# Softmax denominators summed on GpSimd instead of TensorE, and the key and value loads moved to ScalarE's DMA queue

## Chip, cores and metric

One Trainium2 chip, 8 cores, each running the same program on its own part of the data. The metric is the device time of one execution in microseconds, taken on the slowest core. The cores exchange nothing; each writes its own part of the output.

## The reference, cut to what matters

The whole is one layer of four blocks on `x` of shape (2, 4096, 4096): full attention, a feed-forward matmul with LoRA, a convolution with block-local attention, and the feed-forward again. The change lies in the first block:

```python
x = x + attn_a(layernorm(x))            # 32 heads of 128, 8 key/value heads
#   q = rope(xn @ wq + bq); k = rope(xn @ wk + bk); v = xn @ wv + bv
#   scores = einsum("bqhd,bkhd->bhqk", q, k) / sqrt(128)
#   probs  = softmax(scores)            # over 4096 keys, no mask
#   out    = einsum("bhqk,bkhd->bqhd", probs, v)
x = x + ffn(layernorm(x))               # x @ kernel + bias + LoRA terms
x = x + attn_b(layernorm(x))            # convolution, attention in blocks of 128
x = x + ffn(layernorm(x))
```

## The kernel before, in words

Each core takes one batch and 1024 of its 4096 tokens, with one more token at either side for the convolution (1026 in all). It computes keys and values of all 4096 tokens by itself. The stages stand one after another: `p0` (layer norm, K, V and Q, written to DRAM as `kT_s`, `v_s`, `qT_s`), `build_lora` (the gated sum of the LoRA matrices, on VectorE), `p1` (the attention), `ffn`, `p3` (convolution and block attention), `ffn` again. Between most of them all engines wait for everything; between `build_lora` and `p1` there is no such barrier.

There is no scheduler. Every engine runs its instructions in the order in which the Python code calls `op` and `dma`. A call returns a token, and `after=[...]` turns tokens into semaphore waits in front of the new instruction (L60 to L99). All work of an engine carries one counter (`T` TensorE, `V` VectorE, `S` ScalarE, `G` GpSimd), so an instruction that waits is waited for by all that is queued behind it on its engine, and an engine's DMA issues stand in the same queue as its computing.

`p1` (L674) loops over 8 key/value heads `j`, 4 query heads `u` for each, and 3 query tiles `qt` of 342 tokens: 96 tiles. A tile runs over the 4096 keys in 16 steps `pr` of two 128-key chunks:

- TensorE: two matmuls `ps_s` <- `kjb`, `qhb` (L767), scores transposed, keys on the partitions.
- ScalarE: one `Exp` over both chunks, `pb` <- `ps_s` (L793), 128x684, into one of two `pb` buffers. Before it may overwrite a buffer, the reader of two steps earlier must be done.
- TensorE, one step behind: `ps_pv` += `vjb` x `pb` (L750) and `ps_dn` += ones x `pb` (L753), for each chunk. `ps_dn` is the softmax denominator; the all-ones stationary sums over the 128 keys on the partitions and spreads the sum over all partitions.
- After step 15: ScalarE takes `dnl_sb` = Ln(`ps_dn`) (L807) and `rc_sb` = Exp(-`dnl_sb`) (L812), VectorE multiplies `tt_sb` = `ps_pv` * `rc_sb` (L815) and adds the input, `xoc` (L820), and SyncE stores it to `xh` (L829).

SyncE's queue holds, in this order: the load of the query head `qhb` (L728), then for each tile the load `x0c` (L739) and the store. So the query load of a head stands behind the last store of the head before. GpSimd's queue holds in this stage only the loads of `kjb` (L715) and `vjb` (L719), 1 MB each, for key/value head `j`; they wait for the end of head `j - 2`. Ahead of them in that queue stand the loads and copies of `build_lora` (L1043, L1046, L1089, L1096, L1101). The first score matmul also waits for a token that `build_lora` leaves, the matmul into `ps_g` (L1031), since `ps_g`'s PSUM is used again.

Of the kernel before, what the change touches and what calls it, by code (L numbers as in the profile page):

```python
# [9 lines left out]
F32 = mybir.dt.float32  # L10
BF16 = mybir.dt.bfloat16
AF = mybir.ActivationFunctionType
OP = mybir.AluOpType
# [34 lines left out]
class KB:  # L48
# [625 lines left out]
    def p1(self):  # L674
        p = self
        guard = getattr(self, "t_psg_guard", None)
        QT = 342
        st1 = ExitStack()
        kjb = [self.sb(st1, f"kjb{k}", [128, SEQ], BF16) for k in range(2)]
        vjb = [self.sb(st1, f"vjb{k}", [128, NCH, DH], BF16) for k in range(2)]  # L680
        qhb = [self.sb(st1, f"qhb{k}", [128, TE], BF16) for k in range(2)]
        pb = [self.sb(st1, f"pb{k}", [128, 2 * QT], BF16) for k in range(2)]
        dnl_sb = self.sb(st1, "dnl_sb", [128, QT], F32)
        rc_sb = self.sb(st1, "rc_sb", [128, QT], F32)
# [5 lines left out]
        ps_dn = self.ps(st1, "ps_dn", [128, QT])  # L690

        kv = ["kv0", "kv1"]
        qr = ["qr0", "qr1"]
        xr = ["xr0", "xr1", "xr2"]
        stq = ["st0", "st1", "st2"]
        t_kvld = {}
# [3 lines left out]
        t_exp = {}  # L700
        t_pvdn = {}
        t_upd = {}
        t_updL = []
        t_stmL = []
        t_rc1p = None
        t_rc2p = None
        t_t1p = None
        t_uprev = None
        t_t1prev = [None, None]
        ti_g = 0  # L710

        for j in range(KVH):
            jp = j % 2
            a = [t_jdone[j - 2]] if j >= 2 else []
            p.dma("gpsimd", kv[jp], lambda g, j=j, jp=jp: g.dma_start(  # L715
                out=kjb[jp][:], in_=self.kT_s[j], max_dma_last_dim=8192),
                after=a)
            t_kvld[j] = p.dma("gpsimd", kv[jp], lambda g, j=j, jp=jp:
                              g.dma_start(out=vjb[jp][:],  # L719
# [3 lines left out]
            for u in range(4):  # L723
                qh = 4 * j + u
                qp = qh % 2
                a = [t_qdone[qh - 2]] if qh >= 2 else []
# [3 lines left out]
                for qt in range(3):  # L730
                    c0 = qt * QT
                    xp = ti_g % 2
                    pvp = ti_g % 2
                    ps_pv = ps_pv_b[pvp]
                    a = []
# [6 lines left out]

                    def mk_pvdn(pr, jp, ps_pv=ps_pv):
                        def pvdn(t, jp=jp, pr=pr, sp=pr % 2):
                            first = (pr == 0)
                            last = None
                            for h2 in range(2):
                                kc = pr * 2 + h2
                                lst = (pr == 15) and h2 == 1
                                t.matmul(ps_pv[:], vjb[jp][:, kc, :],  # L750
                                         pb[sp][:, h2 * QT:(h2 + 1) * QT],
                                         start=(first and h2 == 0), stop=lst)
                                last = t.matmul(ps_dn[:], self.ones_mat[:],  # L753
                                                pb[sp][:, h2 * QT:(h2 + 1) * QT],
                                                start=(first and h2 == 0),
                                                stop=lst)
                            return last
                        return pvdn

                    for pr in range(16):  # L760
                        sp = pr % 2
# [11 lines left out]
                        a = [t_kvld[j], t_qld[qh]]  # L773
# [5 lines left out]
                        if pr >= 1:  # L779
                            a = [t_exp[1 - sp]]  # L780
                            if pr == 1:
                                if t_t1prev[pvp] is not None:
                                    a.append(t_t1prev[pvp])
                                if t_rc1p:
                                    a.append(t_rc1p)
                            t_pvdn[1 - sp] = p.op("tensor",
                                                  mk_pvdn(pr - 1, jp),
                                                  after=a)
                        a = [t_smm]
                        if sp in t_pvdn:  # L790
                            a.append(t_pvdn[sp])
                        t_exp[sp] = p.op("scalar", lambda sc, sp=sp, qh=qh:
# [5 lines left out]
                                                 a=2)[:, :, 0:QT],  # L798
                                             AF.Exp, scale=ISQD,
                                             bias=self.negM[:, qh:qh + 1]),  # L800
                                         after=a)
                    t_pvdn[1] = p.op("tensor", mk_pvdn(15, jp),
                                     after=[t_exp[1]])
                    a = [t_pvdn[1]]
                    if t_rc2p:
                        a.append(t_rc2p)
                    t_rc1p = p.op("scalar", lambda sc: sc.activation(  # L807
                        dnl_sb[:], ps_dn[:], AF.Ln), after=a)
                    a = [t_rc1p]
                    if t_t1p:  # L810
# [5 lines left out]
                                                 rc_sb[:], op=OP.mult),  # L816
                                 after=[t_rc2p, t_pvdn[1]] +
                                       ([t_uprev] if t_uprev else []))
# [192 lines left out]
    def build_lora(self):  # L1011
# [9 lines left out]
               for k in range(2)]  # L1021
# [8 lines left out]
                   self.tok("V")])  # L1030
        self.t_psg_guard = t_gb  # L1031
        t_gbe = p.op("vector", lambda v: v.tensor_copy(g3bc[:], ps_g[:]),
                     after=[t_gb])
        lr = ["lr0", "lr1"]
        t_ld = {}
# [623 lines left out]
```

How the kernel before makes its waits and increments, by code:

```python
            def w(e, sem=sem, v=v):  # L75
                e.wait_ge(sem, v)
# [9 lines left out]
        def run(e, fn=fn, sem=sem):  # L86
            fn(e).then_inc(sem, 1)
# [9 lines left out]
        def run(e, fn=fn, sem=sem):  # L97
            fn(e).then_inc(sem, 16)
```

## Time and profile before

| what | value |
|---|---|
| median of 3 runs | 9974.55 us |
| lowest and highest run | 9769.35 and 10168.95 us |
| the profiled execution | 9737.62 us |
| its span, slowest core (core 3) | 9736.1 us |
| spans of the 8 cores | 9533.0 to 9736.1 us |
| granted TensorE clock of the cores | 0.802 to 0.815 of full |

The span is the time from the first to the last instruction of the slowest core, 1.5 us short of the execution's own time. A profile is of one execution, here one that was 2.4% shorter than the median run. Positions in the trace are given in us from the span's start.

### The profile page before, as it was taken

To read this page: it belongs to the slowest core of one execution; us is meant where nothing else is said; L and a number is where in the kernel's file an instruction comes from. 1 tells how busy PE (TensorE), PEld (TensorE's weight loads), DVE (VectorE), ACT (ScalarE), POOL (GpSimd) and SP (SyncE) were. 2 spreads that over 40 slices of the span, in tenths; PEclk is the share of its full clock that TensorE was granted. 3 is DMA by queue.
4 is the path that set the end of the run, shared out by engine and by line. 5 is a ranking of instruction groups with operands and counts; after the bars stand their busy time and mean duration, and the time that the engine had idled before them with its cause. 6 is when DMAs were issued, how large, how long until landed. Compare 5 with 4: busy or idle time off the path is not lost.

```text
span 9736.1 us, 83985 instructions; the slowest of 8 cores (9533.0 to 9736.1 us)
## 1 busy us (share of the span) xinstructions
PE 6080.2 (62%) x29918; PEld 2739.9 (28%) x29918; DVE 1560.4 (16%) x2704; ACT 1920.6 (20%) x2263; POOL 236.4 (2%) x319
## 2 busy tenths in 40 slices
PE   2545545776883667777777246662699984432299
PEld 1212212332331333333333122221344432100144
DVE  2343341000225100000000320003100003000401
ACT  0111110000110566666666100001000012000100
POOL 0000000000000000000000000000000000000000
PEclk8766667888896889889899667776899995655699
DMA  6325324223443311111111435554244430444265
GB/s 93 61 50 85 65 50 86 64 64 94 88 88 71 43 30 29 27 30 29 28 21 21 37 47 75 73 74 44 50 76 78 74 61 3 61 61 65 26 140 137
DMA packets 408795, 583.91 MB, mean 60 GB/s; under 512 B 84884, under 2 KB 265236, under 8 KB 407382
## 3 DMA queue, kind: packets, MB, share of 16 engines
q0 software_dynamic: 174576, 296.01, 21.1%
q1 hardware_dynamic: 233830, 282.52, 13.2%
q8 instruction: 267, 4.37, 0.2%
q14 instruction: 122, 1.00, 0.0%
HBM read 696.59 MB, written 125.91 MB: 84 GB/s over the span
## 4 chain that ended last, share of the span: by engine, by line
PE 45%; DMA 22%; DVE 12%; ACT 11%; issue 5%; SPq 2%; another core or an unknown queue 2%; DVEq 1%; ACTq 0%; POOL 0%; POOLq 0%
PE ps_c L1195 10%; DMA x1c<-xh 8%; DMA x2c<-xh 6%; ACT pb L793 5%; PE ps_q L587 5%; PE ps_f L961 5%; PE ps_k L515 5%; PE ps_pv L750 4%; DVE lntmp L320 4%; PE ps_k L417 3%; PE ps_dn L753 3%; PE ps_s L767 3%; DMA qhb<-qT_s 2%; DMA ksw<-kf 2%; DVE lnst L323 2%
## 5 line engine op out<-in xcount | busy, mean ns | idle before, releaser
L793 ACT ACTIVATE pb<-ps_s,negM 128x684 bf16<-128x684 f32 x1536 | 1265.1, 830 | 874.0 <-PE ps_s L767 846.5
L961 PE MATMUL ps_f<-lnx,fw 128*128 128x512 bf16 (+1 forms) x5120 | 1007.1, 352 | 361.1 <-DVE xoc L997 333.3
L750 PE MATMUL ps_pv<-pb,vjb 128*128 128x342 bf16 x3072 | 949.7, 317 | 261.0 <-ACT pb L793 141.5
L767 PE MATMUL ps_s<-qhb,kjb 128*128 128x342 bf16 x3072 | 718.1, 322 | 497.2 <-DMA qhb<-qT_s 320.2
L1195 PE MATMUL ps_c<-ln,cwb 128*128 128x512 bf16 x4608 | 998.9, 379 | 26.9 <-DMA cwb<-conv_pk 26.9
L753 PE MATMUL ps_dn<-pb,ones_mat 128*128 128x342 bf16 x3072 | 952.0, 317 | 0.0
L417 PE MATMUL ps_k<-lnst,wres 128*128 128x512 bf16 x2048 | 553.8, 439 | 428.3 <-DVE lnst L323 425.3
L961 PEld LDWEIGHTS ps_f<-lnx,fw 128*128 128x128 bf16 x5120 | 432.5, 100 | 897.3 <-issue 478.8
L277 PE MATMUL ps_stat<-xb,ones_col 128*1 128x256 bf16 (+2 forms) x704 | 149.9, 390 | 806.4 <-ACT lnx L271 386.3
L1195 PEld LDWEIGHTS ps_c<-ln,cwb 128*128 128x128 bf16 x4608 | 446.5, 97 | 578.9 <-issue 30.7
L587 PE MATMUL ps_q<-lnown,wqcb 128*128 128x512 bf16 (+1 forms) x3072 | 522.9, 326 | 53.3 <-DMA bq_sb<-bq_r 47.5
L750 PEld LDWEIGHTS ps_pv<-pb,vjb 128*128 128x128 bf16 x3072 | 303.9, 99 | 737.7 <-issue 642.3
L767 PEld LDWEIGHTS ps_s<-qhb,kjb 128*128 128x128 bf16 x3072 | 301.1, 99 | 679.9 <-issue 516.6
L1517 PE MATMUL ps_c<-o1x,wsm 128*128 128x512 bf16 x512 | 223.1, 615 | 422.2 <-DVE xoc L1529 410.9
L515 PE MATMUL ps_k<-wres,lnst 128*128 128x512 bf16 x2048 | 469.2, 389 | 0.0
L417 PEld LDWEIGHTS ps_k<-lnst,wres 128*128 128x128 bf16 x2048 | 219.1, 109 | 760.6 <-issue 683.4
L815 DVE TENSOR_TENSOR tt_sb<-ps_pv,rc_sb 128x342 f32<-128x342 f32 x96 | 49.4, 515 | 2068.6 <-ACT rc_sb L812 2068.6
L320 DVE TENSOR_TENSOR lntmp<-xb,m_bc 128x256 f32<-128x256 bf16 (+2 forms) x704 | 350.8, 498 | 74.9 <-DVE rstd_bc L311 4.0
L587 PEld LDWEIGHTS ps_q<-lnown,wqcb 128*128 128x128 bf16 x3072 | 238.4, 100 | 339.0 <-issue 124.5
L753 PEld LDWEIGHTS ps_dn<-pb,ones_mat 128*128 128x128 bf16 x3072 | 305.8, 100 | 93.3
L277 PEld LDWEIGHTS ps_stat<-xb,ones_col 128*1 128x1 bf16 x704 | 69.1, 104 | 889.1 <-issue 856.7
L997 DVE SCALAR_TENSOR_TENSOR xoc<-ps_f,fb,x1c 128x512 f32<-128x512 f32 x160 | 103.1, 645 | 1319.8 <-DMA x1c<-xh 1201.1
(170 smaller groups left out, 3129.5 us busy)
## 6 DMA issues: line engine op xcount, KB each, us to landing
cwb<-conv_pk POOLq DMA_DIRECT2D x72, 1024.0 KB, 7.7
fw<-fker_pk POOLq DMA_DIRECT2D x64, 1024.0 KB, 9.7
xb<-xkv POOLq DMA_DIRECT2D x8, 4096.0 KB, 56.7
ln_cache<-lnst SPq DMA_DIRECT2D x8, 4096.0 KB, 41.8
lnst<-ln_cache SPq DMA_DIRECT2D x8, 4096.0 KB, 17.7
wqcb<-wq_pk POOLq DMA_DIRECT2D x32, 1024.0 KB, 11.1
x1c<-xh SPq DMA_DIRECT2D x128, 256.0 KB, 7.9
xh<-xoc SPq DMA_DIRECT2D x128, 256.0 KB, 8.2
```

The source lines that it names most:

```text
L277: t.matmul(ps_stat[0:1, 0:wt], self.ones_col[:], msh[:, kc, mso:mso + wt], start=(kc == 0), stop=(kc == NCH - 1))
L320: ta = p.op("vector", lambda v, kc=kc: v.tensor_tensor(self.lntmp[:, 0:wt], src[:, kc, soff:soff + wt], self.m_bc[:, 0:wt], op=OP.subtract ...
L417: t.matmul(ps_k[kp][:], wres[:, kc, ko * DH:(ko + 1) * DH], lnst[:, kc, :], start=(kc == 0), stop=(kc == NCH - 1))
L515: [t.matmul(ps_k[kp][:], lbuf[:, kc, pc * 128:(pc + 1) * 128], wres[:, kc, hf * 512:(hf + 1) * 512], start=False, stop=(kc == NCH - 1)) fo ...
L587: t.matmul(ps_q[qp][:, c0:c0 + wt], wqcb[qp][:, kc, :], lnown[:, kc, c0:c0 + wt], start=(kc == 0), stop=(kc == NCH - 1))
L750: t.matmul(ps_pv[:], vjb[jp][:, kc, :], pb[sp][:, h2 * QT:(h2 + 1) * QT], start=(first and h2 == 0), stop=lst)
L753: last = t.matmul(ps_dn[:], self.ones_mat[:], pb[sp][:, h2 * QT:(h2 + 1) * QT], start=(first and h2 == 0), stop=lst)
L767: last = t.matmul(ps_s[sp][:, h2 * 512:h2 * 512 + QT], kjb[jp][:, kc * 128:(kc + 1) * 128], qhb[qp][:, c0:c0 + QT], start=True, stop=True)
L793: sc.activation(pb[sp][:].rearrange("p (a b) -> p a b", a=2), ps_s[sp][:].rearrange("p (a b) -> p a b", a=2)[:, :, 0:QT], AF.Exp, scale=IS ...
L961: t.matmul(ps_f[fp][:, 0:wt], wcb[dp][:, kc, :], lnx[:, kc, c0:c0 + wt], start=(kc == 0), stop=False)
L1195: last = t.matmul(ps_c[fp][:], cwb[opr][:, kc, :], ln3[:, kc, qt * ST + tap:qt * ST + tap + ST], start=(tap == 0 and kc == 0), stop=(tap = ...
L1517: last = t.matmul(ps_c[fp][:], wsm3[dp][:, kc, :], o1x[:, kc, qt * ST:(qt + 1) * ST], start=(kc == 0), stop=(kc == WCH - 1))
```

## The change

Four things are done in `p1` and one in `build_lora`.

1. The matmuls of the denominator (L753) go. In their place GpSimd keeps a float32 accumulator `gacc` (128x342, two buffers by tile): in step 0 it adds the two halves of `pb` into it, in steps 1 to 15 it adds each half in an instruction of its own. The second waits for the first, and the first for the last of the step before.
2. The `Exp` that overwrites a `pb` buffer waits for the adds on it too.
3. After the last step one float32 matmul `ps_dn` <- `ones_mf`, `gacc` sums over the partitions. It stands on TensorE behind the last `ps_pv` matmuls and ahead of the next tile's scores.
4. The loads of `kjb` and `vjb` are issued by ScalarE.
5. The token that `build_lora` leaves is that of the copy out of `ps_g` instead of the matmul into it.

```diff
+        t_omf = p.op("vector", lambda v: v.memset(ones_mf[:], 1.0))
...
-            p.dma("gpsimd", kv[jp], lambda g, j=j, jp=jp: g.dma_start(
+            p.dma("scalar", kv[jp], lambda g, j=j, jp=jp: g.dma_start(
...
-            t_kvld[j] = p.dma("gpsimd", kv[jp], lambda g, j=j, jp=jp:
+            t_kvld[j] = p.dma("scalar", kv[jp], lambda g, j=j, jp=jp:
...
-                                last = t.matmul(ps_dn[:], self.ones_mat[:],
-                                                pb[sp][:, h2 * QT:(h2 + 1) * QT],
-                                                start=(first and h2 == 0),
-                                                stop=lst)
...
+                        if sp in t_ga:
+                            a.append(t_ga[sp])
                         t_exp[sp] = p.op("scalar", lambda sc, sp=sp, qh=qh:
...
+                        if pr == 0:
+                            a = [t_exp[sp]]
+                            if t_dnm[gp] is not None:
+                                a.append(t_dnm[gp])
+                            t_ga[sp] = p.op("gpsimd",
+                                lambda g, sp=sp, gp=gp: g.tensor_tensor(
+                                    gacc[gp][:], pb[sp][:, 0:QT],
+                                    pb[sp][:, QT:2 * QT], op=OP.add),
+                                after=a)
+                        else:
+                            t_ga1 = p.op("gpsimd",
+                                lambda g, sp=sp, gp=gp: g.tensor_tensor(
+                                    gacc[gp][:], gacc[gp][:],
+                                    pb[sp][:, 0:QT], op=OP.add),
+                                after=[t_exp[sp], t_ga[1 - sp]])
+                            t_ga[sp] = p.op("gpsimd",
+                                lambda g, sp=sp, gp=gp: g.tensor_tensor(
+                                    gacc[gp][:], gacc[gp][:],
+                                    pb[sp][:, QT:2 * QT], op=OP.add),
+                                after=[t_ga1])
+                    t_pv[1] = p.op("tensor", mk_pv(15, jp), after=[t_exp[1]])
+                    a = [t_ga[1], t_omf]
+                    if t_rc1p:
+                        a.append(t_rc1p)
+                    t_dnm[gp] = p.op("tensor", lambda t, gp=gp: t.matmul(
+                        ps_dn[:], ones_mf[:], gacc[gp][:], start=True,
+                        stop=True), after=a)
+                    a = [t_dnm[gp]]
...
-        self.t_psg_guard = t_gb
+
         t_gbe = p.op("vector", lambda v: v.tensor_copy(g3bc[:], ps_g[:]),
                      after=[t_gb])
+        self.t_psg_guard = t_gbe
```

In the rows of order below, `[waits ...]` names semaphores: `T`, `V`, `S`, `G` are the counters of TensorE, VectorE, ScalarE and GpSimd, `kv0` and `qr0` those of the key/value and query loads. Line numbers are those of the changed kernel where it is named. GpSimd's queue from the end of `build_lora` into `p1`, before:

```order
L1096 DMA b_catR<-bacc 32x1024 [waits V] x4
L1101 DMA b_catR<-b_sh 32x2x2048
L715 DMA kjb<-kT_s 128x4096
L719 DMA vjb<-v_s 128x32x128
...
L715 DMA kjb<-kT_s 128x4096 [waits T]
```

and the same place in the changed kernel, with the first adds of the first tile:

```order
L1123 DMA b_catR<-bacc 32x1024 [waits V] x4
L1128 DMA b_catR<-b_sh 32x2x2048
L808 TENSOR_TENSOR gacc<-pb 128x342 [waits S]
L814 TENSOR_TENSOR gacc<-gacc,pb 128x342 [waits S,G]
L819 TENSOR_TENSOR gacc<-gacc,pb 128x342 [waits G]
```

The loads have left this queue, and 31 adds for each tile stand in it, every one but a tile's first behind a wait for GpSimd's own counter.

TensorE at the boundary of two tiles, before: the last matmuls of one tile and the first of the next.

```order
L753 MATMUL ps_dn<-pb,ones_mat 128x342
L767 MATMUL ps_s<-qhb,kjb 128x342 [waits kv0,qr0,S]
L767 MATMUL ps_s<-qhb,kjb 128x342
...
L750 MATMUL ps_pv<-pb,vjb 128x342 [waits S]
L753 MATMUL ps_dn<-pb,ones_mat 128x342
```

The same place in the changed kernel:

```order
L756 MATMUL ps_pv<-pb,vjb 128x342 [waits S]
L756 MATMUL ps_pv<-pb,vjb 128x342
L827 MATMUL ps_dn<-gacc,ones_mf 128x342 [waits G,V]
L770 MATMUL ps_s<-qhb,kjb 128x342 [waits kv0,qr0,S]
L770 MATMUL ps_s<-qhb,kjb 128x342
```

The next tile's scores now stand behind a matmul that waits for GpSimd's last add.

ScalarE where a key/value head ends and the next begins, in the changed kernel (before, the two DMA rows are not there and the `Exp` rows wait for `T` alone):

```order
L833 ACTIVATE dnl_sb<-ps_dn 128x342 [waits T,S]
L838 ACTIVATE rc_sb<-dnl_sb 128x342 [waits S,V]
L720 DMA kjb<-kT_s 128x4096 [waits T]
L724 DMA vjb<-v_s 128x32x128
L794 ACTIVATE pb<-ps_s,negM 128x684 [waits T,G] x16
```

The loads for head `j` stand behind every `Exp` of head `j - 1`.

## Rows read from the trace of the kernel before

**Rows 1.** The page, part 1: busy time, share of the span and instructions by engine.

```profile
PE 6080.2 (62%) x29918; PEld 2739.9 (28%) x29918; DVE 1560.4 (16%) x2704; ACT 1920.6 (20%) x2263; POOL 236.4 (2%) x319
```

**Rows 2.** Busy time by stretch: the attention stage, then one tile in it.

```profile
core 3: us, PE busy (x) PEld busy (x) DVE busy (x) ACT busy (x) POOL busy (x), PEclk, DMA share, GB/s
3217.00:5375.00 2158.00, 1573.83 (x9215) 821.25 (x9212) 99.00 (x192) 1349.79 (x1728) 13.45 (x12) 0.90 0.16 26
3237.10:3255.60 18.50, 15.43 (x96) 8.28 (x96) 1.03 (x2) 14.05 (x19) 0.00 (x0) 1.00 0.11 20
```

**Rows 3.** ScalarE's timeline over the end of a tile and of a head.

```profile
3251.88 1.71 ACT L793 ACTIVATE pb<-ps_s,negM 128x684 bf16<-128x684 f32 x2 [0.40 <-PE ps_s L767]
3254.62 0.46 ACT L807 ACTIVATE dnl_sb<-ps_dn 128x342 f32<-128x342 f32 x1 [1.04 <-PE ps_dn L753]
3255.22 0.49 ACT L812 ACTIVATE rc_sb<-dnl_sb 128x342 f32<-128x342 f32 x1
3255.62 1.53 ACT L793 ACTIVATE pb<-ps_s,negM 128x684 bf16<-128x684 f32 x2
...
3273.19 0.46 ACT L807 ACTIVATE dnl_sb<-ps_dn 128x342 f32<-128x342 f32 x1 [1.04 <-PE ps_dn L753]
3273.80 0.49 ACT L812 ACTIVATE rc_sb<-dnl_sb 128x342 f32<-128x342 f32 x1
3284.58 1.55 ACT L793 ACTIVATE pb<-ps_s,negM 128x684 bf16<-128x684 f32 x2 [10.29 <-PE ps_s L767]
```

**Rows 4.** Groups by line and shape: the stage's matmuls and its Exp.

```profile
L793 ACT ACTIVATE pb<-ps_s,negM 128x684 bf16<-128x684 f32 x1536 | 1265.1, 830 | 874.0 <-PE ps_s L767 846.5
L753 PE MATMUL ps_dn<-pb,ones_mat 128*128 128x342 bf16 x3072 | 952.0, 317 | 0.0
L750 PE MATMUL ps_pv<-pb,vjb 128*128 128x342 bf16 x3072 | 949.7, 317 | 261.0 <-ACT pb L793 141.5 <-DVE tt_sb L815 103.4
```

**Rows 5.** TensorE and ScalarE within a tile, timeline.

```profile
3358.91 1.70 ACT L793 ACTIVATE pb<-ps_s,negM 128x684 bf16<-128x684 f32 x2 [0.73 <-PE ps_s L767]
...
3360.18 0.31 PE L750 MATMUL ps_pv<-pb,vjb 128*128 128x342 bf16 x1
3360.32 0.31 PE L753 MATMUL ps_dn<-pb,ones_mat 128*128 128x342 bf16 x1
...
3360.76 0.31 PE L750 MATMUL ps_pv<-pb,vjb 128*128 128x342 bf16 x1
```

**Rows 6.** Groups: VectorE's two-operand work, float32, at 342 and at 1026.

```profile
L820 DVE TENSOR_TENSOR xoc<-tt_sb,x0c 128x342 f32<-128x342 f32 x96 | 49.6, 516 | 23.0 <-DVE tt_sb L815 23.0
L643 DVE TENSOR_TENSOR qbf<-qf,qsw 128x1026 bf16<-128x1026 f32 x32 | 39.3, 1229 | 5.6 <-DVE qsw L637 5.2
```

**Rows 7.** Groups: float32 matmuls and their weight load.

```profile
L306 PE MATMUL ps_bcr<-varrow,ones_row 1*128 1x512 f32 x16 | 15.3, 1056 | 0.0
L306 PEld LDWEIGHTS ps_bcr<-varrow,ones_row 1*128 1x128 f32 x44 | 12.3, 285 | 9.0 <-issue 7.5
L306 PE MATMUL ps_bcr<-varrow,ones_row 1*128 1x256 f32 x24 | 9.9, 502 | 0.0
```

**Rows 8.** VectorE's timeline at the end of a tile.

```profile
3255.95 0.52 DVE L815 TENSOR_TENSOR tt_sb<-ps_pv,rc_sb 128x342 f32<-128x342 f32 x1 [17.33 <-ACT rc_sb L812]
3256.64 0.52 DVE L820 TENSOR_TENSOR xoc<-tt_sb,x0c 128x342 f32<-128x342 f32 x1 [0.17 <-DVE tt_sb L815]
```

**Rows 9.** Waits of the attention stage.

```profile
PE ps_s L767 <- DMA qhb<-qT_s: 320.2, 31, 15.7
PE ps_s L767 <- DMA vjb<-v_s: 177.0, 1, 177.0
```

**Rows 10.** GpSimd's timeline at the end of build_lora.

```profile
3196.26 0.56 POOL L1101 DMA_DIRECT2D b_catR<-b_sh  x1
3196.79 0.61 POOL L715 DMA_DIRECT2D kjb<-kT_s  x1
3207.27 1.73 POOL L719 DMA_DIRECT2D vjb<-v_s  x1 [9.88 <-issue]
```

**Rows 11.** DMA issues: KB each, median us from issue to landing.

```profile
qhb<-qT_s SPq DMA_DIRECT2D x32, 256.5 KB, 5.6
vjb<-v_s POOLq DMA_DIRECT2D x8, 1024.0 KB, 11.8
```

**Rows 12.** The chain that ended last: a key/value head's first query load, then another.

```profile
3485.20 9.63 DMA qhb<-qT_s
3554.45 4.63 DMA qhb<-qT_s
```

More of the change, by code:

```diff
@@ L682, in p1 @@
         pb = [self.sb(st1, f"pb{k}", [128, 2 * QT], BF16) for k in range(2)]
+        gacc = [self.sb(st1, f"gacc{k}", [128, QT], F32) for k in range(2)]
+        ones_mf = self.sb(st1, "ones_mf", [128, 128], F32)
         dnl_sb = self.sb(st1, "dnl_sb", [128, QT], F32)
@@ L700, in p1 @@
         t_exp = {}
-        t_pvdn = {}
+        t_pv = {}
+        t_ga = {}
         t_upd = {}
@@ L704, in p1 @@
         t_stmL = []
+        t_dnm = [None, None]
         t_rc1p = None
@@ L733, in p1 @@
                     pvp = ti_g % 2
+                    gp = ti_g % 2
                     ps_pv = ps_pv_b[pvp]
@@ L741, in p1, with mk_pv, pv @@
                         in_=self.i["xown"][:, qh, c0:c0 + QT]), after=a)
-                    def mk_pvdn(pr, jp, ps_pv=ps_pv):
-                        def pvdn(t, jp=jp, pr=pr, sp=pr % 2):
+                    def mk_pv(pr, jp, ps_pv=ps_pv):
+                        def pv(t, jp=jp, pr=pr, sp=pr % 2):
                             first = (pr == 0)
@@ L749, in pvdn @@
                                 lst = (pr == 15) and h2 == 1
-                                t.matmul(ps_pv[:], vjb[jp][:, kc, :],
-                                         pb[sp][:, h2 * QT:(h2 + 1) * QT],
-                                         start=(first and h2 == 0), stop=lst)
-                                last = t.matmul(ps_dn[:], self.ones_mat[:],
-                                                pb[sp][:, h2 * QT:(h2 + 1) * QT],
-                                                start=(first and h2 == 0),
-                                                stop=lst)
+                                last = t.matmul(
+                                    ps_pv[:], vjb[jp][:, kc, :],
+                                    pb[sp][:, h2 * QT:(h2 + 1) * QT],
+                                    start=(first and h2 == 0), stop=lst)
                             return last
-                        return pvdn
+                        return pv
                     for pr in range(16):
@@ L780, in p1 @@
                             a = [t_exp[1 - sp]]
[L781 to L788, printed above, removed]
+                            if pr == 1 and t_t1prev[pvp] is not None:
+                                a.append(t_t1prev[pvp])
+                            t_pv[1 - sp] = p.op("tensor", mk_pv(pr - 1, jp),
+                                                after=a)
                         a = [t_smm]
-                        if sp in t_pvdn:
-                            a.append(t_pvdn[sp])
+                        if sp in t_pv:
+                            a.append(t_pv[sp])
+                        if sp in t_ga:
+                            a.append(t_ga[sp])
                         t_exp[sp] = p.op("scalar", lambda sc, sp=sp, qh=qh:
@@ L801, in p1 @@
                                          after=a)
-                    t_pvdn[1] = p.op("tensor", mk_pvdn(15, jp),
-                                     after=[t_exp[1]])
-                    a = [t_pvdn[1]]
+                        if pr == 0:
[6 more added lines that the diff above has]
+                                    pb[sp][:, QT:2 * QT], op=OP.add),
+                                after=a)
+                        else:
[17 more added lines that the diff above has]
+                    a = [t_dnm[gp]]
                     if t_rc2p:
@@ L816, in p1 @@
                                                  rc_sb[:], op=OP.mult),
-                                 after=[t_rc2p, t_pvdn[1]] +
+                                 after=[t_rc2p, t_pv[1]] +
                                        ([t_uprev] if t_uprev else []))
```

## Prediction

> **What bounds the kernel now.** I read the page first: TensorE is busy 62% of the span and GpSimd 2% [rows 1], so on an average GpSimd looks free. An average over stages doesn't price this change. The view by stretch does: the attention runs from 3217 to 5375, 2158 us, with TensorE busy 1574, ScalarE 1350 and GpSimd 13 [rows 2]. In one undisturbed tile of 18.5 us TensorE is busy 15.4 at the full clock (2.4 GHz, granted 1.00) and ScalarE 14.1. The reader is to see two engines close to each other, so that lightening one can gain only what lies between them.
>
> ScalarE's timeline gives the period: from Ln to Ln 3273.19 - 3254.62 = 18.57 us a tile [rows 3]. Two steps take 2.11 us there, of which the two Exps are 1.71 and 0.40 is idle. Within a step TensorE starts a matmul every 0.145 us (3360.18 to 3360.32 [rows 5]); six make 0.87 us, one Exp 0.83 [rows 4]. At the end of a head ScalarE sits idle 10.3 us [rows 3], and the waits say for what: TensorE waits 320.2 us in 31 times for the query load [rows 9]. 96 x 18.57 + 320 = 2103 of the 2158; the rest is TensorE coming back from an idle stretch.
>
> **What it removes.** 32 of 96 matmuls a tile, 0.29 us a step. Without them TensorE needs 4 x 0.145 = 0.58 us a step and ScalarE's 0.855 (1.71 for two) would set the pace: 16 x (1.055 - 0.855) = 3.2 us a tile, 307 us in all. This is the most the idea holds, and only if the adds hide under 0.855 us a step.
>
> **What it adds: 31 dependent adds a tile on GpSimd.** The trace of before has no two-operand work on GpSimd, so I bound one add by other engines' rows. Below: VectorE does a float32 operation of two operands and the same 342 elements in 0.516 us [rows 6]. Above: the same kind over 1026 elements, three times as many, takes 1.229 [rows 6]. Outside of these it would have to beat the fastest row of such work, or be slower an element than any row of this size. Between them I take 0.83, the ScalarE row of 684 elements a partition [rows 4]: an add reads 2 x 342 = 684, and an engine that takes in one element at a time needs about that row's time. Each add waits for the one before it through a semaphore. What that costs on one engine: VectorE 23.0 / 96 = 0.24 us between L815 and L820 [rows 6], ScalarE 3255.22 - 3254.62 - 0.46 = 0.14 [rows 3]; I take the middle, 0.19. An add thus comes every 0.83 + 0.19 = 1.02 us, between 0.516 + 0.24 = 0.76 and 1.229 + 0.24 = 1.47.
>
> A step has two of them, 2.04 us against 1.055 now. The Exp of step n waits for the adds of step n - 2, takes 0.83 and ends while the adds of n - 1 run (2.04), so from a tile's first step on GpSimd never waits: TensorE (0.58, or 1.14 at half clock) and ScalarE (0.83) are hidden under it. The adds of a tile take 31 x 1.02 = 31.6 us.
>
> **The boundary between tiles.** The summing matmul waits for the last add, and the next tile's scores are queued behind it, so nothing of this is hidden: last add to matmul 0.15 (an Exp that ends at 3358.91 + 1.70 = 3360.61 lets a matmul start at 3360.76 [rows 5]); the float32 matmul with its weight load 1.3, from 1.056 for 512 columns and 0.285 for the load [rows 7], taken high since 342 columns at that rate are 0.7, and TensorE comes to it half idle (ends 0.8 and 1.5); to Ln 0.13; from the start of Ln to the end of the first Exp of the next tile 1.7 (3255.62 + 0.77 - 3254.62, half of the pair's 1.53 [rows 3]); to GpSimd 0.15. Together 3.4 us. A tile takes 31.6 + 3.4 = 35.0 us, 96 of them 3360.
>
> GpSimd may also meet VectorE here. The trace has `xoc`, 0.516 us with both operands in SBUF, start at 3256.64 [rows 8], and the first Exp of the next tile ends at 3256.4: just when the first add would start. The Trainium skill ("SBUF", Who interferes with whom) says that a VectorE instruction with two SBUF inputs contends with a GpSimd instruction that reads SBUF. No run here shows it yet; the rows would price it at 96 x 0.516 = 50 us at most. I leave it at nothing in the sum and inside the range.
>
> **Heads.** At 31 head ends the query load is still behind the last store in SyncE's queue, and GpSimd has nothing to do meanwhile: 320 us stay [rows 9].
>
> **Keys and values.** On GpSimd's queue they were issued a whole head ahead. On ScalarE they stand behind the last Ln and Exp of the head before, seven times exposed. They start some 2 us ahead of the query load (which waits for VectorE's two operations and the store) and need about 12 [rows 11] plus an issue of 1; the query load took 9.6 where it shared the queues with such a prefetch, and 4.6 without [rows 12]. So at those seven ends the values land last, by some 3 us (0 to 8, the upper if the loads slow each other): 7 x 3 = 21 us, at most 60. ScalarE does nothing else then.
>
> **The start.** ScalarE's queue is empty in `build_lora`, so the first loads go out about 170 us earlier and the 177 us wait for `vjb` [rows 9] goes. But GpSimd's queue is in order, and the adds stand behind `build_lora`'s DMAs, the last at 3196.26 + 0.56 [rows 10]. The third Exp waits for the first adds, so all but two steps of the first tile wait until 3197. The gain is 3217 - 3197 = 20 us, not 177. The other guard token, the `ones_mf` memset and the last barrier with `G` cost nothing: all lie under that wait, or a microsecond.
>
> **Sum.** 3197 + 3360 + 320 + 21 = 6898 for the end of the stage, against 5375: +1523 us. What follows has no edit. 9737.6 + 1523 = 11,261 for an execution like the profiled one. That one lies below all three runs (9769 to 10,169) and 237 under the median; I add 90 for that: **11,350 us**. Add intervals of 0.9 to 1.15 us give this case its own range, 11,000 to 11,740.
>
> **Rivals.** (a) *GpSimd keeps up with VectorE*: an add every 0.76, tile 23.4 + 3.4 = 26.8, stage end 3197 + 2573 + 341 = 6111, +736, with the same 90 10,560. For it: same shape, same kind of instruction. Against: a different engine, for which nothing in the trace speaks. (b) *GpSimd at half VectorE's speed*: 2 x 0.516 + 0.24 = 1.27, tile 39.4 + 3.4 = 42.8, stage end 7647, +2272, 12,100. For it: an engine that fetches its two operands one after the other needs VectorE's time twice, and GpSimd's own rows, all DMA issues, don't speak against that. The Trainium skill ("GPSIMD Engine Reference", Performance versus the Vector engine) gives 1.96 times VectorE's time for such an add on 2048 elements, which is this rival. The same section's 2.6 cycles an element at 1.2 GHz would be 0.74 us for 342, an estimate, which with 0.19 between adds makes 0.93 and nearly my forecast. No run here shows either. (c) *As slow as the 1026-element row*: 1.47, tile 49.0, stage end 8242, 12,700. (d) *Not slower*: the adds hide under ScalarE. It decides at one number: the stage breaks even when 96 x (31i + 3.4) + 341 + 3197 = 5375, i = 0.51 us between adds, waits included. If i is 0.3, ScalarE sets the pace: 15 x 0.855 + 0.6 + 3.4 = 16.8 us a tile, 96 x 1.77 = 170 less, 20 less at the start, 21 more for the loads: 9738 - 169 = 9569 and, with the 90, 9660, within 2%. For it: 1.7 us of idle GpSimd a step. Against: VectorE's 0.516 for the operation alone is already over the limit.
>
> **Chances.** Forecast 0.55, (a) 0.13, (b) 0.21, (c) 0.08, (d) 0.03. The range 10,650 to 12,150 holds the forecast, (b) and the upper part of (a), and leaves out (c), (d) and the rest of (a), some 0.2. Two per cent is about what a measurement of this kernel can tell from no change: only (d) is there, so faster 0.01, same 0.02, slower 0.97.
>
> **What would show it.** Of after: GpSimd busy over nine tenths within a tile; adds starting every 1.02 us; Ln to Ln 35 us; ScalarE's Exp waiting for GpSimd instead of TensorE; TensorE busy under a third of the stage and part of it at the lower clock; some 12 to 14 us before the first matmul of a key/value head; first add at 3197. An interval at or under 0.51, or adds of one step that overlap, would make the prediction wrong; an interval of 0.8 or 1.3 leaves the mechanism and moves the size.

## The result, and the profile after

The changed kernel takes 11,201.66 us (median of 10 runs, 11,025.36 to 11,356.28) where the kernel before, beside it, takes 9903.71 (10 runs). The ratio is 1.143, 95% interval 1.134 to 1.153: slower, as forecast, and 148 us under the forecast of 11,350. In many executions of any version the cores of one die or of both run some per cent longer at a lower granted clock; the ratios leave such executions out, the medians do not, and three versions in the table below, marked *, ran in no other way. The stages that the change doesn't touch took 7350 to 7760 us on the slowest cores of the 13 profiled executions, so what follows is measured on the attention stage: from the end of `build_lora`'s last DMA issue to the issue of the last store of `p1`. Over cores 0, 1, 3 and 6 it took 2146 to 2178 us before and 3496 to 3509 after, some 1340 more: the size of the whole result, which is 1298 between the medians.

Page of after, parts 1, 2 and 4. Part 2 cuts the span in 40 slices, in tenths:

```profile
PE 6785.1 (60%) x27038; PEld 2625.1 (23%) x27038; DVE 1594.5 (14%) x2705; ACT 1924.0 (17%) x2271; POOL 2631.2 (23%) x3279
...
POOL 0000000000057666767667650000000000000000
PEclk8677778888755555555555556666668887565589
...
PE 34%; POOL 22%; DMA 18%; DVE 10%; issue 6%; ACT 5%; SPq 2%; another core or an unknown queue 1%; POOLq 1%; DVEq 0%; ACTq 0%
POOL gacc L814 11%; PE ps_c L1222 11%; POOL gacc L819 10%; DMA x1c<-xh 8%; PE ps_q L587 5%; PE ps_k L515 4%; DMA x2c<-xh 4%; PE ps_f L987 4%; DVE lntmp L320 3%; PE ps_k L417 3%; DVE lnst L323 2%; PE ps_dn L827 1%; PE ps_stat L277 1%; DMA lnst<-ln_cache 1%
```

GpSimd went from 2% busy [rows 1] to 23%, the whole rise in the attention, and the two lines of its adds (L814, L819) are 21% of the chain that ended last. The stage by itself, and its waits, on core 1:

```profile
3151.00:6660.00 3509.00, 2019.07 (x6324) 641.92 (x6324) 132.39 (x192) 1350.69 (x1733) 2412.67 (x2977) 0.55 0.08 17
```

```profile
ACT pb L794 <- POOL gacc L819: 1269.3, 1228, 1.4
...
POOL gacc L808 <- ACT pb L794: 672.4, 95, 18.6
...
PE ps_s L770 <- DMA qhb<-qT_s: 204.7, 24, 10.8
...
PE ps_s L770 <- DMA vjb<-v_s: 94.6, 7, 14.9
```

The columns of the first are those of [rows 2]; a wait shows us in total, times, and the longest. ScalarE's work is the same 1350 us; the Exp now waits 1269 us for GpSimd's adds, 1228 times, where it waited for scores before [rows 4]. TensorE is busy 2019 us with two thirds of its matmuls, because its granted clock fell from 0.90 [rows 2] to 0.55, most of the stage at the lower of its two levels (1.2 GHz). GpSimd waits only for the first Exp of each tile. Its own timeline shows the pace:

```profile
3211.62 0.79 POOL L819 TENSOR_TENSOR gacc<-gacc,pb 128x342 f32<-128x342 f32 x1
3212.55 0.83 POOL L814 TENSOR_TENSOR gacc<-gacc,pb 128x342 f32<-128x342 f32 x1
3213.53 0.79 POOL L819 TENSOR_TENSOR gacc<-gacc,pb 128x342 f32<-128x342 f32 x1
3218.32 0.77 POOL L808 TENSOR_TENSOR gacc<-pb 128x342 f32<-128x342 bf16 x1 [4.01 <-ACT pb L794]
...
3247.28 0.79 POOL L819 TENSOR_TENSOR gacc<-gacc,pb 128x342 f32<-128x342 f32 x1
3261.73 0.77 POOL L808 TENSOR_TENSOR gacc<-pb 128x342 f32<-128x342 bf16 x1 [13.66 <-ACT pb L794]
```

A pair of adds takes 3213.53 - 3211.62 = 1.91 us, 0.953 each from start to start. Between tiles GpSimd is idle 4.0 us, at the head end shown 13.7 (13.4 in the mean of 31: 17.3 at the 7 where a key/value head ends too, 12.3 at the other 24). What lies in the 4.0 us, in the timeline of all engines:

```profile
3214.67 1.48 PE L827 MATMUL ps_dn<-gacc,ones_mf 128*128 128x342 f32 x2 [2.37 <-POOL gacc L819]
3215.38 0.15 PEld L770 LDWEIGHTS ps_s<-qhb,kjb 128*128 128x128 bf16 x1 [0.23 <-issue]
3215.95 1.35 PE L770 MATMUL ps_s<-qhb,kjb 128*128 128x342 bf16 x4
...
3216.30 0.46 ACT L833 ACTIVATE dnl_sb<-ps_dn 128x342 f32<-128x342 f32 x1 [4.88 <-PE ps_dn L827]
3216.91 0.49 ACT L838 ACTIVATE rc_sb<-dnl_sb 128x342 f32<-128x342 f32 x1
3217.30 1.54 ACT L794 ACTIVATE pb<-ps_s,negM 128x684 bf16<-128x684 f32 x2
...
3218.33 1.14 DVE L846 TENSOR_TENSOR xoc<-tt_sb,x0c 128x342 f32<-128x342 f32 x1 [0.17 <-DVE tt_sb L841]
```

The last add ends at 3214.32, the float32 matmul shows as two records until 3216.15, then come Ln, the reciprocal and the first Exp of the next tile, until about 3218.1. From Ln to Ln a tile inside a head takes 33.5 us, 18.57 before [rows 3]:

```profile
3293.09 0.46 ACT L833 ACTIVATE dnl_sb<-ps_dn 128x342 f32<-128x342 f32 x1 [4.88 <-PE ps_dn L827]
...
3326.59 0.46 ACT L833 ACTIVATE dnl_sb<-ps_dn 128x342 f32<-128x342 f32 x1 [4.87 <-PE ps_dn L827]
```

### The profile page after: what moved, and what is told of

Its sections match the earlier page's. It is cut to its first block, busy times and chain, and to the rows that moved or that the text cites. A ratio compares the mean times of both kernels' runs of the same rounds, so it can differ in the third digit from the quotient of the medians.

```text
span 11237.8 us, 87556 instructions; the slowest of 8 cores (11046.5 to 11237.8 us)
## 1 busy us (share of the span) xinstructions
PE 6785.1 (60%) x27038; PEld 2625.1 (23%) x27038; DVE 1594.5 (14%) x2705; ACT 1924.0 (17%) x2271; POOL 2631.2 (23%) x3279
## 4 chain that ended last, share of the span: by engine, by line
PE 34%; POOL 22%; DMA 18%; DVE 10%; issue 6%; ACT 5%; SPq 2%; another core or an unknown queue 1%; POOLq 1%; DVEq 0%; ACTq 0%
POOL gacc L814 11%; PE ps_c L1222 11%; POOL gacc L819 10%; DMA x1c<-xh 8%; PE ps_q L587 5%; PE ps_k L515 4%; DMA x2c<-xh 4%; PE ps_f L987 4%; DVE lntmp L320 3%; PE ps_k L417 3%; DVE lnst L323 2%; PE ps_dn L827 1%; PE ps_stat L277 1%; DMA lnst<-ln_cache 1%
## 5 line engine op out<-in xcount | busy, mean ns | idle before, releaser
L756 PE MATMUL ps_pv<-pb,vjb 128*128 128x342 bf16 x3072 | 1069.9, 449 | 1105.6 <-ACT pb L794 1037.4
L987 PE MATMUL ps_f<-lnx,fw 128*128 128x512 bf16 (+1 forms) x5120 | 1089.8, 372 | 363.3 <-DVE xoc L1023 338.7
L770 PE MATMUL ps_s<-qhb,kjb 128*128 128x342 bf16 x3072 | 1103.4, 466 | 311.7 <-DMA qhb<-qT_s 204.7
L814 POOL TENSOR_TENSOR gacc<-gacc,pb 128x342 f32<-128x342 f32 x1440 | 1201.1, 834 | 209.9 <-POOL gacc L819 4.8
L1222 PE MATMUL ps_c<-ln,cwb 128*128 128x512 bf16 x4608 | 1210.6, 436 | 26.9 <-DMA cwb<-conv_pk 26.9
L819 POOL TENSOR_TENSOR gacc<-gacc,pb 128x342 f32<-128x342 f32 x1440 | 1136.8, 789 | 209.5 <-POOL gacc L814 4.8
L756 PEld LDWEIGHTS ps_pv<-pb,vjb 128*128 128x128 bf16 x3072 | 224.0, 106 | 1927.3 <-issue 1901.5
L1222 PEld LDWEIGHTS ps_c<-ln,cwb 128*128 128x128 bf16 x4608 | 499.7, 108 | 737.3 <-issue 729.8
L770 PEld LDWEIGHTS ps_s<-qhb,kjb 128*128 128x128 bf16 x3072 | 371.3, 126 | 811.9 <-issue 659.2
L969 POOL DMA_DIRECT2D fw<-fker_pk x64 | 45.0, 703 | 1600.3 <-PE ps_f L1009 930.9
L1213 POOL DMA_DIRECT2D cwb<-conv_pk x72 | 50.6, 702 | 1211.7 <-PE ps_c L1222 1118.1
```

Source lines behind the costliest of these rows:

```text
L756: last = t.matmul(ps_pv[:], vjb[jp][:, kc, :], pb[sp][:, h2 * QT:(h2 + 1) * QT], start=(first and h2 == 0), stop=lst)
L770: last = t.matmul(ps_s[sp][:, h2 * 512:h2 * 512 + QT], kjb[jp][:, kc * 128:(kc + 1) * 128], qhb[qp][:, c0:c0 + QT], start=True, stop=True)
L814: lambda g, sp=sp, gp=gp: g.tensor_tensor(gacc[gp][:], gacc[gp][:], pb[sp][:, 0:QT], op=OP.add),
L819: lambda g, sp=sp, gp=gp: g.tensor_tensor(gacc[gp][:], gacc[gp][:], pb[sp][:, QT:2 * QT], op=OP.add),
L987: t.matmul(ps_f[fp][:, 0:wt], wcb[dp][:, kc, :], lnx[:, kc, c0:c0 + wt], start=(kc == 0), stop=False)
L1222: last = t.matmul(ps_c[fp][:], cwb[opr][:, kc, :], ln3[:, kc, qt * ST + tap:qt * ST + tap + ST], start=(tap == 0 and kc == 0), stop=(tap = ...
```

## The experiments

Stage times are those of cores 0, 1, 3 and 6 of the profiled execution, measured as above. The whole time beside them is a median of only 2 to 7 runs for every version but before and after, so the stage decides.

| run | stage, us | whole, us |
|---|---|---|
| before | 2146 to 2178 | 9904 |
| after | 3496 to 3509 | 11,202 |
| adds on VectorE | 2516 to 2525 | 10,192 |
| half of the adds | 2187 to 2200 | 9761 |
| before, loads on ScalarE | 2084 to 2089 | 9665 |
| after, loads one head ahead | 3474 to 3479 | 10,971 |
| two chains of adds | 3053 to 3057 | 10,756 |
| one wide add a step | 3177 to 3178 | 10,895 |
| after, all loads ahead | 3228 to 3230 | 10,996* |
| bf16 summing matmul | 3396 to 3410 | 11,147 |
| removed matmuls put back | 3505 to 3510 | 11,304* |
| before, all loads ahead | 1759 to 1762 | 9220 |
| that, half of the sums on VectorE | 1799 to 1805 (core 6: 1901) | 9661* |

**The adds on VectorE.**

```diff
-                            t_ga[sp] = p.op("gpsimd",
+                            t_ga[sp] = p.op("vector",
...
-                            t_ga1 = p.op("gpsimd",
+                            t_ga1 = p.op("vector",
```

> The 31 adds of a tile run on VectorE instead of GpSimd, all else as in the changed kernel. Theory A (the chain of dependent adds sets the tile): VectorE's rows give 0.52 us for such an operation and 0.17 to 0.24 between two dependent ones, so an add every 0.69 to 0.76 us against 0.95 measured on GpSimd. A tile loses 31 x 0.2 to 0.26 = 6 to 8 us, 96 of them 580 to 770; time near 10,500 (ratio to before 1.05 to 1.09). Rival B (what costs is TensorE at its lower clock, 1.2 GHz): TensorE's work is the same and so is the time, within 1%.

Measured: stage 2516 to 2525, 980 less than after; 10,192 us as a whole. VectorE's timeline at a tile's end:

```profile
3377.62 0.52 DVE L814 TENSOR_TENSOR gacc<-gacc,pb 128x342 f32<-128x342 f32 x1
3378.24 0.52 DVE L819 TENSOR_TENSOR gacc<-gacc,pb 128x342 f32<-128x342 f32 x1
3381.97 0.52 DVE L841 TENSOR_TENSOR tt_sb<-ps_pv,rc_sb 128x342 f32<-128x342 f32 x1 [3.21 <-ACT rc_sb L838]
```

An add every 0.62 us: 31 x (0.953 - 0.62) = 10.3 us a tile, 990 in all, the whole difference. The direction was A's; its size was past what I gave, since I had put 0.17 to 0.24 between two dependent operations and it is 0.10. B falls: the matmuls are the same. Even here the kernel is slower than before.

**Half of the adds.**

```diff
-                            t_ga[sp] = p.op("gpsimd",
-                                lambda g, sp=sp, gp=gp: g.tensor_tensor(
-                                    gacc[gp][:], gacc[gp][:],
-                                    pb[sp][:, QT:2 * QT], op=OP.add),
-                                after=[t_ga1])
+                            t_ga[sp] = t_ga1
```

> From step 1 on only the first half of pb is added, 16 adds a tile instead of 31; the denominators leave out 15 of 32 chunks. Theory A: the chain shrinks to 16 x 0.95 = 15.2 us, under 16 Exps at 0.855; with the boundary of 4.2 us a tile takes 19.4, or 16 x 1.14 + 4.2 = 22.5 if TensorE stays at 1.2 GHz with four matmuls a step. So 11 to 14 us a tile less, 1080 to 1380 in all, time 9,850 to 10,150. Rival B (lower clock alone): no change. Rival C (the boundary costs most): less than 300 us gained.

Measured: stage 2187 to 2200, 1310 less, in the range given; 9761 us, a little below it. With one add a step, each behind the last, a step takes 0.98 us, where 0.953 was put. TensorE came back to a granted clock of 0.83 without any change to its own work: its low clock in the changed kernel followed from waiting.

**The removed matmuls put back**, beside the adds, into a PSUM tile that nobody reads.

```diff
+                                last = t.matmul(
+                                    ps_du[:], self.ones_mat[:],
+                                    pb[sp][:, h2 * QT:(h2 + 1) * QT],
+                                    start=(first and h2 == 0), stop=lst)
```

> The changed kernel with the 32 removed matmuls of a tile put back (into a PSUM tile that nobody reads), beside the adds. Rival B (TensorE's fall to 1.2 GHz carries part of the loss): with more to do TensorE is granted a higher clock (0.55 of full now), and the stage gets 50 to 100 us shorter through a shorter float32 matmul and first scores at each tile's boundary. Theory A: TensorE has room for six matmuls a step in 1.91 us at either clock (0.87 or 1.71), so the stage stays within 1% or gains no more than those 100 us: what was removed from TensorE is worth nothing here.

Measured: stage 3505 to 3510, against 3496 to 3509. TensorE's stretch:

```profile
3300.00:6600.00 3300.00, 1832.68 (x8829) 882.65 (x8828) 124.22 (x180) 1267.77 (x1629) 2264.37 (x2794) 0.83 0.08 17
```

The granted clock is 0.83 instead of 0.55 and the stage is the same. This is the plainest answer to both: with GpSimd's chain in place TensorE's lower clock costs nothing, and the 3072 matmuls that were taken away are worth nothing. B's 50 to 100 us at the boundary did not come either.

**Two chains.** The halves of `pb` go into an accumulator each, and a second float32 matmul joins them.

```diff
-                                    gacc[gp][:], gacc[gp][:],
+                                    gacc2[0][gp][:], gacc2[0][gp][:],
                                     pb[sp][:, 0:QT], op=OP.add),
-                                after=[t_exp[sp], t_ga[1 - sp]])
+                                after=[t_exp[sp], t_ch[0]])
...
-                                after=[t_ga1])
+                                after=[t_ch[1]])
```

> The changed kernel with two accumulators, one for each half of pb: 30 adds a tile instead of 31, each waiting for the add two before it instead of the last one, and a second float32 matmul at the end. If the wait between dependent adds is what lies between their spans (0.95 from start to start, 0.81 of span), the interval falls to about 0.83: 30 x 0.83 + 4.2 + 1 to 1.7 for the second matmul = 30.1 to 30.8 us a tile, the stage (3500 us from the end of build_lora to the last store) 280 to 350 us shorter. Rival: the gap is GpSimd's own and no wait; the interval stays, one add less, one matmul more: the stage stays within 100 us of 3500.

Measured: stage 3053 to 3057, 445 less, more than forecast. GpSimd's timeline:

```profile
3399.34 0.83 POOL L816 TENSOR_TENSOR gacc<-gacc,pb 128x342 f32<-128x342 f32 x1
3400.13 0.79 POOL L821 TENSOR_TENSOR gacc<-gacc,pb 128x342 f32<-128x342 f32 x1
3400.88 0.83 POOL L816 TENSOR_TENSOR gacc<-gacc,pb 128x342 f32<-128x342 f32 x1
```

A pair takes 1.54 us, 0.77 an add, less than the span of either: independent adds overlap a little, dependent ones don't. The dependency is worth 0.953 - 0.77 = 0.18 us an add, about a fifth of the interval. The stage agrees: 30 x 0.77, 0.7 of waiting for the second Exp of a tile and 5.2 idle at the boundary, where there are now two summing matmuls, make 29.0 us a tile against 33.5.

**One wide add a step.**

```diff
-                                    gacc[gp][:], gacc[gp][:],
-                                    pb[sp][:, 0:QT], op=OP.add),
+                                    gacc[gp][:], gacc[gp][:],
+                                    pb[sp][:], op=OP.add),
```

> The changed kernel with one add over both halves of pb (684 elements) a step instead of two over 342, a copy in the first step, two float32 matmuls at the end. Same number of elements. If an add is nearly all elements (0.06 us fixed, 0.75 for 342), a step takes 1.5 + 0.06 + 0.14 = 1.70 against 1.91: 16 steps and a boundary of 5.5 make 32 us a tile, the stage 100 to 180 us shorter. If it is mostly a fixed cost (0.4 or more of 0.81), a step takes 1.36 or less and the stage is over 400 us shorter.

Measured: stage 3177 to 3178, 325 less, between the two cases. GpSimd's timeline has 13 of them in one row:

```profile
3404.04 21.05 POOL L813 TENSOR_TENSOR gacc<-gacc,pb 128x684 f32<-128x684 f32 x13
```

21.05 / 13 = 1.62 us for 684 elements against 0.953 for 342: (1.62 - 0.953) / 342 = 1.95 ns an element, and 0.29 us for everything else, the wait included. Seven tenths of an interval are elements. So an add over 342 costs more in its fixed part than my first case said (0.20) and far less than the second.

**The loads.** In the kernel before, only the key and value loads go to ScalarE's queue, with the later guard token:

```diff
-            p.dma("gpsimd", kv[jp], lambda g, j=j, jp=jp: g.dma_start(
+            p.dma("scalar", kv[jp], lambda g, j=j, jp=jp: g.dma_start(
...
-        self.t_psg_guard = t_gb
...
+        self.t_psg_guard = t_gbe
```

> The kernel before with only the key and value loads on ScalarE's queue and the later guard token; denominators on TensorE as before. Theory A: seven head ends lose 3 to 8 us each (20 to 56), the first two tiles run beside build_lora and gain 60 to 70; together -50 to 0, no measurable change. Rival D (a good part of the loss is the loads losing their prefetch): 100 us or more slower, and at each key/value head's start TensorE waits over 25 us.

Measured: stage 2084 to 2089, 60 to 90 less; the whole 9665 against 9895, ratio 0.985 with an interval of 0.949 to 1.021. The whole time alone leaves this open, the stage does not: no loss, so D falls. ScalarE's timeline shows where the start ends:

```profile
3022.21 0.46 ACT L807 ACTIVATE dnl_sb<-ps_dn 128x342 f32<-128x342 f32 x1 [1.04 <-PE ps_dn L753]
3123.39 0.49 ACT L812 ACTIVATE rc_sb<-dnl_sb 128x342 f32<-128x342 f32 x1 [100.72 <-DVE tt_sb L815]
```

Without adds on GpSimd two tiles run beside `build_lora`, and the second then waits 101 us for `tt_sb`, which stands on VectorE behind the LoRA sums. The start gave what was expected: the second query head begins 65 to 69 us earlier after `build_lora`'s last issue. What did not come is the loss of 20 to 56 us at the head ends. On core 1:

```profile
PE ps_s L767 <- DMA qhb<-qT_s: 208.7, 24, 10.9
...
PE ps_s L767 <- DMA vjb<-v_s: 86.3, 7, 12.7
```

Together 295 us; over cores 0, 1, 3 and 6 these waits are 287 to 296, and before they were 282 to 320. At the seven key/value ends TensorE had waited 12 to 13 us in the mean already, for a query load that shared the queues with the prefetch; now it waits about as long for the values.

**After, with the loads one head ahead**: `load_kv(j + 1)` is called at the second query head of `j`.

> The changed kernel with the loads of key/value head j + 1 issued by ScalarE one query head into j, so that they are prefetched again. Theory A: the wait for vjb goes and the attention stage is 20 to 60 us shorter than that of the changed kernel. Rival D: over 200 us shorter.

Measured: stage 3474 to 3479 against 3496 to 3509, 24 less. The whole came out 230 under after's; the stage tells that nine tenths of this is from elsewhere.

**After, with the query load ahead too.**

```diff
-                t_qld[qh] = p.dma("sync", qr[qp], lambda s, qh=qh, qp=qp:
-                                  s.dma_start(out=qhb[qp][:],
-                                              in_=self.qT_s[qh]), after=a)
...
                 for qt in range(3):
+                    if qt == 1 and qh + 1 < H:
+                        load_q(qh + 1)
```

> The changed kernel with key and value loads one head ahead and the query load of the next head issued one tile into the present one. A head end costs GpSimd 13.7 us of idle time against 4.0 to 4.2 at other tile ends. Theory A: the 31 head ends become tile ends, the stage 3476 - 31 x (8 to 9.6) = 3180 to 3230 us. Rival: something else is late there and less than 100 us is gained.

Measured: stage 3228 to 3230, 247 less, 8.0 us for each of 31 heads. GpSimd's wait for the first Exp of a tile:

```profile
POOL gacc L822 <- ACT pb L808: 390.4, 95, 5.4
```

390.4 / 95 = 4.1 us: every head end is now a tile end.

**The summing matmul in bf16.**

```diff
-                        ps_dn[:], ones_mf[:], gacc[gp][:], start=True,
+                        ps_dn[:], self.ones_mat[:], gbf[gp][:], start=True,
                         stop=True), after=a)
```

> The changed kernel with the last add of a tile written as bf16 and the summing matmul in bf16 with the old all-ones stationary. The float32 pair of matmuls took 1.48 us in the trace between the last add and Ln; a bf16 one takes 0.3 to 0.5. Theory A: the boundary shrinks from 4.0 by 1.0 to 1.3 us, the stage from 3500 to 3375 to 3405 us. Rival: the wait for GpSimd's result is what is long, the matmul's form matters little: stage over 3450.

Measured: stage 3396 to 3410, 98 less, or 1.0 us a tile. The boundary in GpSimd's timeline:

```profile
3606.30 0.77 POOL L809 TENSOR_TENSOR gacc<-pb 128x342 f32<-128x342 bf16 x1 [2.97 <-ACT pb L795]
```

2.97 instead of 4.01: a quarter of the boundary is what float32 costs over bf16 in this matmul. The rest is the bf16 matmul and the way through Ln, the reciprocal and the first Exp; no run tried to shorten it, nor to put the next tile's scores ahead of the summing matmul.

**A version that beats both**: the kernel before with both kinds of loads ahead, denominators on TensorE.

> The kernel before (denominators on TensorE) with the key and value loads on ScalarE's queue one head ahead and the query load of the next head issued one tile into the present one. Theory: the 320 us that TensorE waits for query loads go, with part of what it spends at the lower clock after each (50 us), and the start and prefetch terms seen with the loads alone (75 us of the stage): the stage falls from 2160 to 1720 to 1780 us, the whole by 380 to 440 us, ratio 0.955 to 0.965. Rival: TensorE without its pauses is granted a lower clock and half of it is lost: ratio 0.98 or more.

Measured: 9220 us against 9846, ratio 0.957, interval 0.949 to 0.965; stage 1759 to 1762. The stage on core 1, and TensorE's longest waits in it:

```profile
3166.00:4929.00 1763.00, 1457.46 (x8979) 780.10 (x8978) 97.00 (x188) 1314.75 (x1692) 0.89 (x2) 0.99 0.16 33
```

```profile
PE ps_pv L764 <- ACT pb L807: 148.1, 643, 2.9
PE ps_pv L764 <- DVE tt_sb L829: 141.5, 86, 1.9
```

No wait for a load is left and the granted clock is 0.99 instead of 0.90 [rows 2]. The stage gained 400 us. On the four cores 72 to 75 of it lie ahead of the second query head (the start, as with the loads alone), and 312 to 344 behind it, where TensorE had waited 282 to 320 for loads. The 16 to 45 that are left may be the slow matmuls after each pause; no run takes these by themselves.

**On that version, half of the sums on VectorE**: one add a step there, the other half on TensorE.

```diff
-                                last = t.matmul(ps_dn[:], self.ones_mat[:],
-                                                pb[sp][:, h2 * QT:(h2 + 1) * QT],
-                                                start=(first and h2 == 0),
-                                                stop=lst)
+                                if h2 == 1:
+                                    last = t.matmul(ps_dn[:], self.ones_mat[:],
+                                                    pb[sp][:, QT:2 * QT],
+                                                    start=first, stop=False)
```

> On the version with the loads ahead: the first half of every pb is summed on VectorE (one add a step, 0.62 us measured, under the 0.855 of an Exp), the second half stays on TensorE, one float32 matmul joins them. TensorE has five matmuls a step instead of six. If a step's 1.055 us comes from TensorE's six matmuls in the ring with the Exp, it falls by 0.10 to 0.15, and the boundary grows by 0.7 to 1.3: stage 1760 minus 0 to 160 us. Rival: the ring of waits between scores, Exp and the second matmuls sets 1.055 and not their number; then only the boundary's loss is left, stage 1760 plus 60 to 130.

Measured: stage 1799 to 1805 on cores 0, 1 and 3, 40 more than 1760. Core 6, granted 0.84 in the stage where these had 0.99, took 1901. ScalarE's timeline:

```profile
3611.64 1.56 ACT L815 ACTIVATE pb<-ps_s,negM 128x684 bf16<-128x684 f32 x2 [0.46 <-PE ps_s L787]
3613.65 1.56 ACT L815 ACTIVATE pb<-ps_s,negM 128x684 bf16<-128x684 f32 x2 [0.46 <-PE ps_s L787]
```

Two steps take 2.01 us instead of 2.11: a matmul less buys 0.05 us a step, not the 0.145 of its own time, and the boundary takes it back: from Ln to Ln a tile takes 18.6 us in both versions. So the expectation's first case is not met (the step fell by half of what it said), and the rival is half right: the boundary lost 0.8 us, within its 0.7 to 1.3, but the 16 steps gave 0.7 back. Nearly all of the 40 us is the start: VectorE's adds stand behind the LoRA sums, as GpSimd's stood behind the DMAs, so the first tiles can't run beside `build_lora`, and the third Ln comes 43 us after `build_lora`'s last issue instead of 8. Half of the denominators moved off TensorE bring nothing to a tile here, even on an engine that keeps up.

## Why the prediction was right, point by point

- **What bounds.** As said: the chain of dependent adds, in the traces of after and in five runs. Moving the chain, halving it and cutting its waits each moved the stage by what the interval says (990 worked out, 980 measured, on VectorE); putting TensorE's work back moved nothing.
- **The adds.** Forecast 0.83 + 0.19 = 1.02 us, measured 0.81 + 0.14 = 0.953. Choosing the row of 684 elements on ScalarE for the operation was lucky to 3%. It is not the mechanism: the wide add shows 1.95 ns an element and a fixed part. The ends were 0.76 and 1.47, and nothing in the trace of before excluded either. 31 x 0.953 = 29.5 us a tile against 31.6: 200 us of the sum, the term that was most off.
- **Rival (b).** The Trainium skill ("GPSIMD Engine Reference", Performance versus the Vector engine) has GpSimd 1.96 times slower than VectorE at 2048 elements. Here, at 342, the ratio is 0.953 / 0.62 = 1.54 from start to start and 0.81 / 0.516 = 1.57 by spans. By its 2.6 cycles an element at 1.2 GHz an add of 342 would be 0.74 us, an estimate, which is near the 0.77 of independent adds; the slope measured here, 1.95 ns, is 2.3 cycles at that clock. The rival's 1.27 us between adds did not come.
- **The boundary.** Forecast 3.4 us, measured 4.0 between spans. The term that was short is the float32 matmul with its surroundings: 0.15 + 1.3 + 0.13 forecast, and from the last add's end (3214.32) to Ln (3216.30) it is 2.0.
- **Heads.** Forecast 320 us, measured 247 when taken away. "320 us stay" was right about the wait and too high in size. 320 is core 3's of before, the highest of the four cores; the others waited 282 to 301. After, all load waits together are 282 to 299. And taking one away gains less than its length: at the 24 ends without a key load GpSimd is idle 12.3 us instead of 4.0, and 8.3 x 31 = 257.
- **Keys and values.** Forecast 21 us over before, by values that land some 3 us after the query load. Against before hardly any of it is there: at the seven ends TensorE waits 12.4 to 13.5 us for the values, where it had waited 11.8 to 12.8 for the query load beside the prefetch, some 3 us in all. The prediction compared the values with one query load that landed in 9.6 us [rows 12]; the wait at these ends was near 12 already. The 24 us that the loads one head ahead gained are measured against after, and that they equal the 21 is luck.
- **The start.** Forecast: the first add at the end of `build_lora`'s queue. Its last DMA issue there starts at 3150.55 and the first add at 3151.10. Right, and the earlier loads bought only this.
- **Sum.** GpSimd's 672.4 us of waiting are 64 x 4.0 and 31 x 13.4, so a head end adds 9.4 to a tile's. (3509 - 31 x 9.4) / 96 = 33.5 us a tile: the tiles took 144 us less than the 3360 forecast and the heads with the loads some 50 less than 341, together the 192 by which 3701 missed 3509. The 90 us added for the median were about right in size by chance: 9738 + 1340 = 11,078, and the median is 124 above that, for which no run shows a cause.
- **The signs to look for.** Two were wrong. GpSimd is busy 85% while its adds run and 75% of a tile (25.1 of 33.5 us), not nine tenths: a sixth of every interval is the wait, and the prediction's own terms, 0.83 in 1.02, had 81%. And TensorE is busy 58% of the stage, not under a third: at the lower clock the same matmul counts for more busy time, 449 ns in the mean for L756 against 317 [rows 4]. Here busy time was no measure of TensorE's load. The others came: the Exp waits for GpSimd, part of the stage is at the lower clock, a key/value head starts with 12 to 15 us of waiting, and the first add comes at the end of `build_lora`.

## What to carry to other kernels

Price work moved to an idle engine in the place where it goes: two operations of 0.95 us each against a step of 1.06 decide, whatever the share of idle time over the span. Count the waits of a chain as part of each link, and what is queued behind its result at each boundary. And look first at what the bounding engine waits for: the same stage had some 300 us of load waits, and issuing two loads earlier gained 4% where moving its matmuls lost 14%.

## What the runs showed of the hardware that I had not expected

VectorE and GpSimd held each other up where both read SBUF. `xoc` took 0.516 us in all 96 cases before [rows 6]; after, by its line's view, it took up to 1.14, with a median of 1.07, and GpSimd's second add of the tile, which is 0.83 elsewhere, took 0.92:

```profile
L846 DVE TENSOR_TENSOR xoc<-tt_sb,x0c x96: 516/1067/1140, 3184.3 to 6659.9; 128x342 f32<-128x342 f32 x96
```

```profile
3219.24 0.92 POOL L814 TENSOR_TENSOR gacc<-gacc,pb 128x342 f32<-128x342 f32 x1
```

In the timeline above `xoc` starts 0.01 us after GpSimd's first add of the tile and ends 0.38 after that add. With the adds on VectorE, and so none on GpSimd, `xoc` is 0.516 again in all 96 cases, and so it is in after at the end of every head, where GpSimd has no add to do. The Trainium skill ("SBUF", Who interferes with whom) says that a VectorE instruction with two SBUF inputs contends with a GpSimd instruction that reads SBUF; the trace agrees. `tt_sb`, which reads one operand from PSUM, stayed at 0.516, but no add of GpSimd runs beside it, so it shows nothing. The price in time is small: `xoc` is not waited for inside a head, and GpSimd's adds lose some 6 us in the stage, where the prediction allowed up to 50 and put nothing in the sum.

Independent adds on GpSimd start 0.77 us apart with spans of 0.83 and 0.79: their spans overlap, and only start to start counts. And a float32 matmul of 342 columns appears as two records with two weight loads, 1.48 us at the lower clock, where I had taken one.
